# Graph passes of a GNN stack: one tile in 64 fetched row by row by SP and ACT, and a ring of 64 tiles

## The chip, the cores and the metric

The kernel runs on one core of a Trainium2 chip. The metric is device time in microseconds, lower is better, of one launch that computes the whole network. Before the change the median of three runs is 6964.95 us (6962.32 to 6966.19).

## What is computed

A graph of 6250 nodes with 256 features and 106,250 edges (padded to 832 tiles of 128, sorted by destination) goes through a hypergraph convolution block, an LSTM, a graph attention layer and a mixture of experts, each added to its input. The change touches the first block alone, which is this, with the edge list in both roles:

```python
def _hypergraph_conv(x, hei, W, b, num_nodes, num_edges):
    src, he = hei[0], hei[1]
    xw = x @ W.T
    ones = jnp.ones((hei.shape[1],), x.dtype)
    deg_n = jax.ops.segment_sum(ones, src, num_segments=num_nodes)
    deg_e = jax.ops.segment_sum(ones, he, num_segments=num_edges)
    d_inv = jnp.where(deg_n > 0, 1.0 / deg_n, 0.0)
    b_inv = jnp.where(deg_e > 0, 1.0 / deg_e, 0.0)
    edge_feat = b_inv[:, None] * jax.ops.segment_sum(xw[src], he, num_segments=num_edges)
    out = d_inv[:, None] * jax.ops.segment_sum(edge_feat[he], src, num_segments=num_nodes)
    return out + b
...
out = _prelu(_hypergraph_conv(out, hyper_edge_index, W1, b1, ...), prelu_a)
out = _hypergraph_conv(out, hyper_edge_index, W2, b2, ...) + x
return _prelu(out, prelu_a)
```

Both index lists hold the graph's edges in both directions, so the four segment sums run over the same sorted list of destinations: rows of a table are gathered by source and summed by destination.

## The kernel before

Each of the four segment sums is one call of `stage_row_pass` (L198): s1 (kind "edge", which also stores the degrees), s2 ("mid", with bias, activation and the next product with a weight), s3 ("edge") and s4 ("last", with bias, activation, the residual and a layer norm). They run one after the other, since each gathers from the table that the one before has stored.

A pass goes over 832 tiles of 128 edges (`NT`), eight tiles (`JT`) to a group, so 104 groups (`NJ`). A group covers a window of 128 destination nodes that starts at its first destination, given in the constant `window`. The gathered rows lie in a ring of `RT` = 32 tiles (`rows`, one row of 256 floats and a one per partition); the loops of SP, ACT, DVE and PE are written over rounds of the ring, four groups each (`RG`), 26 rounds.

The engines of a pass, each with its own program, in step by semaphores:
- POOL (L306) gathers the 128 rows of one tile by an indirect DMA, 1 KB a row, tile after tile in straight-line code; once in eight tiles it waits until PE has summed the tiles whose slots it will overwrite (`summed`).
- PE waits for the eight tiles of a group (`rows_in`) and sums them with one-hot matrices (L563) into one of four PSUM tiles (`part`); a last product with a selection matrix (L571) carries the sum of the destination that two groups share into the next group's PSUM tile.
- ACT copies a finished group to SBUF (L353, `raw`); in s1 it first waits for the landing of earlier stores (`stored`). In s2 and s4 it also copies transposed blocks (L329), in s2 the product (L335), in s4 it takes a square root (L356) that stands amid DVE's work on the group.
- DVE makes the one-hot matrices (L451) three groups ahead and finishes a group (L408 to L446).
- SP stores the finished group to HBM at the window's start (L287): it waits for the group, and for the landing of the store before (`stored`, L285), because neighbouring windows overlap and must be written in order. In s1 it also stores the group's 128 degrees, four bytes each (L289). In s4 it loads two blocks of node data for a group two ahead (L292). The window starts of a round are loaded into registers at the round's head (`windows`, L263): one load of the values, then an address step and a bounds assertion for each register.

`narrow_or_wide` (L190) picks, by two flags on the chip, one of two programs: the one told of here, and one for graphs whose groups span over 128 destinations, which these inputs don't use. DVE and PE have both programs in a pass, SP and ACT one for both cases.

Of the kernel before, what the change touches and what calls it, by code (L numbers as in the profile page):

```python
# [197 lines left out]
def stage_row_pass(nc, cst, name, kind, table, to, degrees=None, w=None, bias=None, own=None, acc=None):  # L198
# [9 lines left out]
    RT = 2 * TIT  # L208
# [6 lines left out]
    with ExitStack() as ctx:  # L215
# [43 lines left out]
        NV = {"edge": 2, "mid": 4, "last": 10}[kind]  # L259

# [5 lines left out]
        @block.sync  # L266
        def _(sp):
            sp.sem_inc(stored, 2 * per_store)
            if kind == "last":
                first = windows(mybir.EngineType.SP, 0, 2)  # L270
                for b in range(2):
                    for c in range(2):
                        sp.dma_start(at_node[b][:, c, :], own[c][bass.ds(first[b], P), :]).then_inc(node_in[b], 16)

            def round_of(i, last):
                first = windows(mybir.EngineType.SP, RG * i, RG if last else RG + firsts_of)
                for u in range(RG):
                    g, b = RG * i + u, u % 2
                    if kind == "edge":
                        sp.wait_ge(scaled, g + 5)  # L280
                    if kind == "mid":
                        sp.wait_ge(made_out, g + 3)
                    if kind == "last":
                        sp.wait_ge(x1_ready, g + 1)
                    sp.wait_ge(stored, per_store * g + 2 * per_store)  # L285
                    frm = y[b] if kind == "mid" else x[b]
                    sp.dma_start(to[bass.ds(first[u], P), :], frm[:]).then_inc(stored, 16)  # L287
                    if per_store == 32:
                        sp.dma_start(degrees[bass.ds(first[u], P), :], raw[u][:, D:D + 1]).then_inc(stored, 16)  # L289
# [5 lines left out]
            with sp.Fori(0, ROUNDS - 1) as i:  # L295
                round_of(i, False)
            round_of(ROUNDS - 1, True)
            sp.wait_ge(stored, per_store * (NJ + 2))
# [12 lines left out]
        def _(act):  # L311
# [3 lines left out]
            if kind == "mid":  # L315
                act.dma_start(by_block[:], degrees[0:NP_, :].rearrange("(b p) o -> b (p o)", p=P)).then_inc(deg_in, 16)
                act.activation(fill[:], cst["ones"][:, 0:1].to_broadcast([P, NT * H8]), ACT.Copy, scale=-BIG
                               ).then_inc(filled, 1)
                act.wait_ge(filled, 1)
                act.dma_start(cst["runs"].rearrange("(p t) h -> p (t h)", p=P), fill[:]).then_inc(fill_stored, 16)  # L320
# [16 lines left out]
            def round_of(i, opening):  # L337
                first = None
                if kind == "last":
                    first = windows(mybir.EngineType.Activation, 0, 2) if opening else \  # L340
                        windows(mybir.EngineType.Activation, RG * i - 2, RG)
                for u in range(RG):
# [10 lines left out]
                    act.activation(raw[u][:, 0:D + 1], part[u][:, 0:D + 1], ACT.Copy).then_inc(raw_ready, 1)  # L353
# [4 lines left out]
            round_of(0, True)  # L358
            with act.Fori(1, ROUNDS) as i:
                round_of(i, False)  # L360
            first = windows(mybir.EngineType.Activation, NJ - 2, 2) if kind == "last" else None
            for g in range(NJ, NJ + 3):
                if turns and g < NJ + 2:
                    copy_turned(g - 2, g % 2, first and first[g - NJ])
                if kind == "mid":
                    copy_made(g - 3, (g + 1) % 2)
            if kind == "mid":
                act.wait_ge(fill_stored, 16)

        @block.vector  # L370
        def _(dve):
# [23 lines left out]
            def finish(g, u):  # L395
# [12 lines left out]
                link(dve.tensor_scalar(inv[:], raw[u][:, D:D + 1], 1.0, None, ALU.max))  # L408
                dve.sem_inc(inverting, 1)
                link(dve.reciprocal(inv[:], inv[:]))  # L410
                if kind == "edge":
                    dve.wait_ge(stored, per_store * g + per_store)
                    dve.tensor_scalar(x[b][:], raw[u][:, 0:D], inv[:, 0:1], None, ALU.mult).then_inc(scaled, 1)
                    return
# [4 lines left out]
                link(dve.scalar_tensor_tensor(out=x[b][:], in0=raw[u][:, 0:D], scalar=inv[:, 0:1], in1=bias,  # L419
# [91 lines left out]
        def _(pe):  # L511
# [26 lines left out]

            def make_and_turn(g, u, opening=False):
# [5 lines left out]
            def groups_of_tiles():  # L545
# [7 lines left out]
                def round_of(i, opening=False, ending=False):  # L553
                    for u in range(RG):
                        g = RG * i + u
                        for t in range(JT * u, JT * u + JT):
                            if t % G4 == 0:
                                pe.wait_ge(rows_in[t // G4], 16 * G4 * i + 16 * G4)
                            if t == JT * u:
                                pe.wait_ge(onehot_ready, 2 * g + 2)  # L560
                            if t == JT * u + JT // 2:
                                make_and_turn(g, u, opening)
                            ins = pe.matmul(part[u][:, 0:D + 1], onehot[:, u, t % JT, :], rows[:, t, 0:D + 1],  # L563
# [17 lines left out]
            def tiles_alone():  # L581
                if kind == "mid":
                    count_starts()
                with pe.Fori(0, ROUNDS) as i:
                    for t in range(RT):
                        if t % G4 == 0:
                            pe.wait_ge(rows_in[t // G4], 16 * G4 * i + 16 * G4)
# [7 lines left out]
                def round_of(i, opening):  # L595
                    for u in range(RG):
# [5 lines left out]
                        for k in range(2):  # L602
                            pe.transpose(part[u][:, k * P:(k + 1) * P], window[u % 2][:, k, :], cst["ident"][:])
                        pe.matmul(part[u][:, D:D + 1], window[u % 2][:, 2, :], cst["ident"][:, 0:1], start=True,
# [1780 lines left out]
def build(nc, io, out):  # L2385
# [5 lines left out]
    with ExitStack() as ctx:  # L2391
# [10 lines left out]
        cst["loads"] = [("slope", io["prelu_a"].to_broadcast([P, 1])), ("ids", io["srcT"])]  # L2402
# [68 lines left out]
def layout(z):  # L2471
# [16 lines left out]
        "idx": tiles(src), "srcT": np.ascontiguousarray(src.T),  # L2488
        "dstT": np.ascontiguousarray(dst.T),
# [34 lines left out]
```

## Time and profile before

| | us |
|---|---|
| median of three runs | 6964.95 |
| the profiled run | 6960.55 |
| its span, first to last instruction | 6959.0 |
| s1, s2, s3, s4 (about 137 to 1221, to 2289, to 3344, to 4416) | 1084, 1068, 1055, 1072 |
| LSTM, attention and experts together | 2543 |

TensorE's granted clock is 0.811 of full speed over the span. The profile was taken on a single core, so there are no other cores to compare with. Engines are named PE (TensorE), PEld (its weight loads), DVE (VectorE), ACT (ScalarE), POOL (GpSimd), SP (SyncE); a letter q after an engine's name is its queue, that is its instruction stream. L12 is line 12 of the kernel. "a<-b" is output and input by the program's names. Idle time is put down to what ended it; "issue" is time in which an engine waited for nothing that the profile shows. A page stands for the whole execution, so a row that adds up all four passes mixes stages with different limits.

### The profile page before, as it was taken

What the parts mean: (1) busy time and instruction counts of PE and PEld (TensorE: products, weight loads), DVE (VectorE), ACT (ScalarE), POOL (GpSimd) and SP (SyncE); (2) the same over time, 40 slices, a digit from 0 to 9 for tenths busy, and PEclk for the clock granted to TensorE, in tenths of its full rate; (3) what the DMA queues carried; (4) which work ended last, traced back from release to release, by engine and by line L of the source; (5) the groups of instructions that cost most, each with busy time, mean ns of one, the idle gap of its engine ahead of it and who ended that gap; (6) DMA issues with size and microseconds to landing.
All of it is one profiled execution on the core that took longest, in us unless ns stands there. A gap on an engine that the chain in (4) does not pass through costs nothing. (4 is left out here: it accounts for less than half of the span.)

```text
span 6959.0 us, 78135 instructions
## 1 busy us (share of the span) xinstructions
PE 4481.2 (64%) x18874; PEld 3561.0 (51%) x18874; DVE 2729.3 (39%) x7382; ACT 966.5 (14%) x2757; POOL 4430.8 (64%) x4610
## 2 busy tenths in 40 slices
PE   4555554666666556656565555799962777666499
PEld 3444443455555444444444444699842545444387
DVE  3111111222222111111455545322275777777544
ACT  2000000111111000000000000343331111111333
POOL 2777775777777677777777777211134777775545
PEclk8787887788888777787788788899976777778699
DMA  5898987444444344444444444126025555554455
GB/s 144 116 118 117 120 118 96 131 117 117 117 117 118 106 118 118 118 118 118 129 141 143 141 142 142 57 59 172 3 65 141 139 141 142 142 140 116 144 87 88
DMA packets 485563, 820.77 MB, mean 118 GB/s; under 512 B 108459, under 2 KB 344100, under 8 KB 485100
## 3 DMA queue, kind: packets, MB, share of 16 engines
q0 software_dynamic: 223760, 583.20, 38.2%
q1 hardware_dynamic: 261436, 232.51, 10.9%
q10 hardware_dynamic: 200, 3.43, 0.1%
q14 instruction: 135, 1.11, 0.1%
q8 instruction: 32, 0.52, 0.0%
HBM read 649.02 MB, written 170.02 MB: 118 GB/s over the span
## 5 line engine op out<-in xcount | busy, mean ns | idle before, releaser
L306 POOL DMA_INDIRECT s_rows<-table,ids x3328 | 3173.5, 954 | 1130.2 <-issue 976.9
L563 PE MATMUL s_part<-s_rows,s_onehot 128*128 128x257 f32 x6656 | 2193.9, 495 | 1649.3 <-DMA s_rows<-table,ids 1593.6
L563 PEld LDWEIGHTS s_part<-s_rows,s_onehot 128*128 128x128 f32 x6656 | 1628.2, 254 | 2119.4 <-issue 1374.1
L408 DVE TENSOR_SCALAR s_inv<-s_raw 128x1 f32<-128x1 f32 x416 | 63.7, 153 | 2711.8 <-ACT s_raw L353 2711.7
L1426 POOL DMA_INDIRECT at_rows<-h_t,ids x832 | 820.6, 986 | 303.2 <-issue 249.0
L1822 PE MATMUL at_part<-at_rows,at_onehot 128*128 128x264 f32 x1664 | 589.6, 482 | 4.0 <-DVE at_onehot L1639 4.0
L451 DVE TENSOR_TENSOR s_onehot<-s_fixed,rel 128x1024 f32<-128x1024 f32 x416 | 507.3, 1220 | 64.1 <-DVE s_row L446 28.6
L353 ACT ACTIVATE s_raw<-s_part 128x257 f32<-128x257 f32 x416 | 160.7, 386 | 2371.3 <-PE s_part L563 1514.7
L1039 POOL COPY acc<-h 128x125 f32 x160 | 66.7, 417 | 559.3 <-DVE h L1067 559.3
L1822 PEld LDWEIGHTS at_part<-at_rows,at_onehot 128*128 128x128 f32 x1664 | 357.2, 236 | 66.8 <-issue 12.5
L2248 POOL DMA_INDIRECT out<-ex_y,ex_ids x112 | 179.7, 1605 | 164.4 <-DMA out<-ex_y,ex_ids 108.2
L1632 DVE TENSOR_TENSOR at_rows<-at_rows,at_ps_w 128x1024 f32<-128x1024 f32 x208 | 250.7, 1205 | 37.2 <-issue 36.7
L571 PE MATMUL s_part<-s_rows,s_sel 128*128 128x257 f32 x824 | 245.9, 380 | 0.0
L984 PE MATMUL sw_ps<-xs,wih 128*128 x1600 | 189.9, 278 | 1.2 <-PEq L940 1.2
L984 PEld LDWEIGHTS sw_ps<-xs,wih 128*128 128x128 f32 x1600 | 185.6, 195 | 1.4 <-issue 1.4
L1923 POOL DMA_INDIRECT xs_d<-ro_f,ro_pos x98 | 96.9, 989 | 117.2 <-DVE ro_pos L2131 88.3
L571 PEld LDWEIGHTS s_part<-s_rows,s_sel 128*128 128x128 f32 x824 | 156.7, 190 | 21.9
L329 ACT ACTIVATE s_xT<-s_psT 128x256 f32<-128x256 f32 x104 | 39.8, 383 | 811.6 <-PE s_psT L529 811.6
L536 PE MATMUL s_psY<-w,s_xT 128*128 128x256 f32 x416 | 146.7, 490 | 1.9 <-ACT s_y L335 1.9
L1639 DVE TENSOR_TENSOR at_onehot<-at_iota,rel 128x512 f32<-128x512 f32 x208 | 140.4, 675 | 0.0
L1058 DVE TENSOR_TENSOR sw_pr<-gs,qc 128x250 f32<-128x250 f32 x100 | 42.1, 421 | 248.3 <-ACT qc L1021 248.3
L984 PE MATMUL sg_ps<-xs,wih 128*128 x960 | 115.0, 279 | 21.1 <-PEq L1236 21.1
(358 smaller groups left out, 5502.1 us busy)
## 6 DMA issues: line engine op xcount, KB each, us to landing
s_rows<-table,ids POOLq DMA_INDIRECT x3328, 2.8
xs_d<-blank SPq DMA_DIRECT2D x38, 1032.0 KB, 13.2
table<-s_x SPq DMA_DIRECT2D x208, 128.0 KB, 2.6
ex_x<-xs_d SPq DMA_DIRECT2D x60, 258.0 KB, 3.3
table<-s_y SPq DMA_DIRECT2D x104, 128.0 KB
s_at_node<-in_x SPq DMA_DIRECT2D x104, 128.0 KB, 2.8
s_at_node<-xn_d SPq DMA_DIRECT2D x104, 128.0 KB, 3.1
x_d<-s_x SPq DMA_DIRECT2D x104, 128.0 KB
```

Of the source, the lines that this page charges most:

```text
L306: pool.indirect_dma_start(rows[:, t % RT, 0:D], None, table[0:NP_, :], bass.IndirectOffsetOnAxis(cst["ids"][:, t:t + 1], 0)).then_inc(rows ...
L353: act.activation(raw[u][:, 0:D + 1], part[u][:, 0:D + 1], ACT.Copy).then_inc(raw_ready, 1)
L451: dve.tensor_tensor(onehot[:, u % OG], iota.unsqueeze(1).to_broadcast([P, JT, P]), cst["rel"][:, 1, bass.ds(JT * g, JT)].unsqueeze(2).to_b ...
L536: ins = pe.matmul(psY[:, 0:D], turned_x[b][:, k, :], w[:, k, :], start=(k == 0), stop=(k == 1))
L563: ins = pe.matmul(part[u][:, 0:D + 1], onehot[:, u, t % JT, :], rows[:, t, 0:D + 1], start=False, stop=(t == JT * u + JT - 1))
L571: pe.matmul(part[(u + 1) % 4][:, 0:D + 1], sel[:, (u + 1) % OG, :], rows[:, t, 0:D + 1], start=True, stop=False).then_inc(summed, 1)
L984: pe.matmul(ps[u][half][:, q * C:(q + 1) * C], wih[:, kk, col:col + P], xs[:, kk, bass.ds(step, 1), :].rearrange("p a c -> p (a c)"), star ...
L1426: pool.indirect_dma_start(rows[:, t % AHEAD, :], None, table, bass.IndirectOffsetOnAxis(cst["ids"][:, t:t + 1], 0)).then_inc(rows_in[t % A ...
L1632: dve.tensor_tensor(rv[:, :, 0:D].rearrange("p t (h d) -> p t h d", h=H8), rv[:, :, 0:D].rearrange("p t (h d) -> p t h d", h=H8), ps_w[:, ...
L1639: dve.tensor_tensor(onehot[:, t:t + G4, :], iota.unsqueeze(1).to_broadcast([P, G4, P]), rel[:, bass.ds(TIT * n + t, G4)].unsqueeze(2).to_b ...
L1822: ins = pe.matmul(part[k][:, 0:W], onehot[:, t, :], row, start=(t % JT == 0), stop=False)
L2248: pool.indirect_dma_start(out, bass.IndirectOffsetOnAxis(ids[u][:, c:c + 1], 0), y[u][:, c, :], None, compute_op=ALU.add).then_inc(added[u ...
```

## The change

The ring becomes 64 tiles (`RT`), and a round eight groups, 13 rounds. POOL leaves out the last tile of every round, 13 gathers in each pass. The 128 rows of that tile are fetched by single DMAs of 1 KB: 84 by SP in chunks of 12, 44 by ACT in chunks of eight (the last has four). Each chunk loads the rows' numbers from a new constant (`row_ids`) into registers and issues one DMA for each. SP puts a chunk ahead of the store of a group, ACT one behind its copy of a group; the first chunk of a round waits until PE has summed the whole round before (`summed`). PE waits for all 128 rows ahead of that tile.

With it come: buffers that were counted by the group of a round are now taken modulo four; the fill that s2 stores in the `runs` table is a sixteenth as wide in SBUF and goes out in 16 DMAs from ACT instead of one; SP and ACT now also hold both programs of `narrow_or_wide` and test two flags in each pass; one more constant is loaded at the start.

```diff
-    RT = 2 * TIT
+    RT = 4 * TIT
...
-            fill = m.sb(f"{name}_fill", [P, NT * H8])
+            fill = m.sb(f"{name}_fill", [P, NT // 2])
...
+        row_in = [m.sem(f"{name}_row_in{q}") for q in range(2)]
+        BY_SP, SP_ROWS, ACT_ROWS = 84, 12, 8
+        SP_LAG = 3 if kind == "mid" else 1
+
+        def load_rows(eng, eng_type, q, i, at, n):
+
+            src = nc.values_load_multi_w_load_instructions(cst["row_ids"][0:1, bass.ds(P * i + at, n)],
+                                                           engines=[eng_type], min_val=0, max_val=NP_ - 1)[1]
+            for k in range(n):
+                eng.dma_start(rows[at + k:at + k + 1, RT - 1, 0:D], table[bass.ds(src[k], 1), :]
+                              ).then_inc(row_in[q], 16)
+
+        def sp_rows(sp, i, c):
+            if SP_ROWS * c < BY_SP:
+                if c == 0 and not (isinstance(i, int) and i == 0):
+                    sp.wait_ge(summed, RT * i + RT)
+                    sp.sem_inc(issue, 1)
+                load_rows(sp, mybir.EngineType.SP, 0, i, SP_ROWS * c, SP_ROWS)
+
+        def act_rows(act, i, c):
+            at = BY_SP + ACT_ROWS * c
+            if at < P:
+                if c == 0 and not (isinstance(i, int) and i == 0):
+                    act.wait_ge(summed, RT * i + RT)
+                    act.sem_inc(issue, 1)
+                load_rows(act, mybir.EngineType.Activation, 1, i, at, min(ACT_ROWS, P - at))
...
-            def round_of(i, last):
+            def round_of(i, last, alone):
                 first = windows(mybir.EngineType.SP, RG * i, RG if last else RG + firsts_of)
                 for u in range(RG):
                     g, b = RG * i + u, u % 2
+                    ahead = (u + SP_LAG) // RG
+                    if not alone and not (last and ahead):
+                        sp_rows(sp, i + ahead, (u + SP_LAG) % RG)
                     if kind == "edge":
                         sp.wait_ge(scaled, g + 5)
...
+            def program(joint):
+                alone = joint == 1
...
+                    for c in range(SP_LAG):
+                        sp_rows(sp, 0, c)
+                with sp.Fori(0, ROUNDS - 1) as i:
+                    round_of(i, False, alone)
+                round_of(ROUNDS - 1, True, alone)
+                sp.wait_ge(stored, per_store * (NJ + 2))
...
+            narrow_or_wide(cst, sp, program)
...
+                if t % RT == RT - 1:
+                    continue
                 pool.indirect_dma_start(rows[:, t % RT, 0:D], None, table[0:NP_, :],
                                         bass.IndirectOffsetOnAxis(cst["ids"][:, t:t + 1], 0)
                                         ).then_inc(rows_in[t % RT // G4], 16)
...
-                act.dma_start(cst["runs"].rearrange("(p t) h -> p (t h)", p=P), fill[:]).then_inc(fill_stored, 16)
+                for q in range(2 * H8):
+                    act.dma_start(cst["runs"].rearrange("(p t) h -> p (t h)", p=P)[:, q * NT // 2:(q + 1) * NT // 2], fill[:]
+                                  ).then_inc(fill_stored, 16)
...
+                    ahead = (u + 1) // RG
+                    if not alone and not (ending and ahead):
+                        act_rows(act, i + ahead, (u + 1) % RG)
...
+            def rows_loaded(i):
+                for q, n in enumerate((BY_SP, P - BY_SP)):
+                    pe.wait_ge(row_in[q], 16 * n * i + 16 * n)
...
                             if t % G4 == 0:
-                                pe.wait_ge(rows_in[t // G4], 16 * G4 * i + 16 * G4)
+                                by_pool = G4 - 1 if t + G4 == RT else G4
+                                pe.wait_ge(rows_in[t // G4], 16 * by_pool * i + 16 * by_pool)
                             if t == JT * u:
                                 pe.wait_ge(onehot_ready, 2 * g + 2)
+                            if t == RT - 1:
+                                rows_loaded(i)
...
+        cst["row_ids"] = m.sb("row_ids", [1, NT // (4 * TIT) * P], I32)
```

## Rows read from the trace of the kernel before

**Rows 1.** Costliest groups: count; busy us, mean ns; idle before, its releaser.

```profile
...
L306 POOL DMA_INDIRECT s_rows<-table,ids x3328 | 3173.5, 954 | 1130.2 <-issue 976.9
...
```

**Rows 2.** View by stretch of the four passes, columns named in its head.

```profile
...
core 0: us, PE busy (x) PEld busy (x) DVE busy (x) ACT busy (x) POOL busy (x), PEclk, DMA share, GB/s
130.00:1220.00 1090.00, 598.23 (x1878) 464.41 (x1876) 199.72 (x523) 40.94 (x106) 788.51 (x832) 0.79 0.85 114
1220.00:2293.00 1073.00, 694.63 (x2501) 548.36 (x2501) 306.02 (x745) 114.48 (x313) 797.08 (x835) 0.83 0.41 118
2293.00:3345.00 1052.00, 627.65 (x1872) 484.16 (x1872) 197.52 (x520) 40.18 (x104) 785.72 (x831) 0.79 0.40 117
3345.00:4420.00 1075.00, 611.46 (x2080) 473.89 (x2080) 534.21 (x1458) 101.26 (x312) 802.20 (x832) 0.80 0.49 140
...
```

**Rows 3.** Waits in the first pass: us, times, longest us.

```profile
...
ACT s_raw L353 <- DMA deg_d<-s_raw: 849.5, 86, 15.7
...
PE s_part L563 <- DMA s_rows<-table,ids: 437.5, 95, 12.0
...
POOL s_rows L306 <- PE s_part L563: 3.0, 10, 0.3
...
```

**Rows 4.** Waits of SP's queue, one row of each pass.

```profile
...
SPq L287 <- DMA deg_d<-s_raw: 712.7, 98, 10.9
...
SPq L285 <- ACT s_y L335: 907.1, 100, 47.1
...
SPq L285 <- DVE s_x L413: 898.9, 100, 18.9
...
SPq L285 <- DVE s_x L434: 785.5, 100, 17.7
...
```

**Rows 5.** Timeline of POOL at the first pass's end: start, us, instruction, idle.

```profile
...
1176.79 0.95 POOL L306 DMA_INDIRECT s_rows<-table,ids  x1 [0.30 <-issue]
1178.04 0.95 POOL L306 DMA_INDIRECT s_rows<-table,ids  x1 [0.30 <-issue]
1221.52 0.95 POOL L306 DMA_INDIRECT s_rows<-table,ids  x1 [42.53 <-PEq L512]
...
```

**Rows 6.** Line L263, 3518 to 3521: duration ns min/median/max, first and last start.

```profile
...
L263 SPq FUSED_REGOPS  x6: 147/147/161, 3519.0 to 3520.3; - x6
...
L263 ACTq FUSED_REGOPS  x4: 147/150/152, 3518.6 to 3519.3; - x4
...
L263 ACTq TENSOR_LOAD <-window x1: 905/905/905, 3517.7 to 3517.7; - x1
L263 SPq TENSOR_LOAD <-window x1: 714/714/714, 3518.2 to 3518.2; - x1
...
```

**Rows 7.** Timeline of SP in the fourth pass, one group: start, us, instruction.

```profile
...
3509.76 0.35 SPq L287 DMA_DIRECT2D x_d<-s_x  x1
3510.29 0.34 SPq L292 DMA_DIRECT2D s_at_node<-in_x  x1
3510.73 0.40 SPq L292 DMA_DIRECT2D s_at_node<-xn_d  x1
...
```

**Rows 8.** Line L289, degree stores: duration ns; then issue to landing.

```profile
...
L289 SPq DMA_DIRECT2D deg_d<-s_raw x104: 332/332/2995, 157.5 to 1212.9; - x104
...
DMA to landing us min/median/max: 7.1/9.5/11.8
```

**Rows 9.** Line L292, the fourth pass's loads: issue to landing.

```profile
...
DMA to landing us min/median/max: 2.6/2.9/3.6
```

**Rows 10.** Tile deg_d: ACT's one load of it, duration ns min/median/max.

```profile
...
L316 ACTq DMA_DIRECT2D s_by_block<-deg_d x1: 599/599/599, 1220.7 to 1220.7; - x1
...
```

**Rows 11.** Timeline of PE in the fourth pass: start, us, instruction, count.

```profile
...
3510.43 1.90 PE L563 MATMUL s_part<-s_rows,s_onehot 128*128 128x257 f32 x8
3512.16 0.60 PE L571 MATMUL s_part<-s_rows,s_sel 128*128 128x257 f32 x2
...
```

**Rows 12.** Line L193, SP's test of the two flags in a later stage.

```profile
...
L193 SPq TENSOR_LOAD <-wide x2: 267/277/287, 6435.7 to 6436.4; - x2
...
```

More of the change, by code:

```diff
@@ L293, in round_of, with sp_rows_alone @@
                                          ).then_inc(node_in[b], 16)
[L295 to L298, printed above, removed]
+            def program(joint):
+                alone = joint == 1
+                if alone:
+                    with sp.Fori(0, ROUNDS) as i:
+                        sp.wait_ge(summed, RT * i + RT)
+                        for c in range(RG):
+                            sp_rows_alone(i, c)
+                else:
+                    for c in range(SP_LAG):
[4 more added lines that the diff above has]
+                sp.wait_ge(stored, per_store * (NJ + 2))
+            def sp_rows_alone(i, c):
+                if SP_ROWS * c < BY_SP:
+                    load_rows(sp, mybir.EngineType.SP, 0, i, SP_ROWS * c, SP_ROWS)
+            narrow_or_wide(cst, sp, program)
         @block.gpsimd
@@ L352, in round_of @@
                     act.sem_inc(issue, 1)
-                    act.activation(raw[u][:, 0:D + 1], part[u][:, 0:D + 1], ACT.Copy).then_inc(raw_ready, 1)
+                    act.activation(raw[u % 4][:, 0:D + 1], part[u % 4][:, 0:D + 1], ACT.Copy).then_inc(raw_ready, 1)
                     if kind == "last":
@@ L356, in round_of, with program, finish_rounds @@
                         act.activation(std[:], var[:], ACT.Sqrt).then_inc(std_ready, 1)
[L358 to L366, printed above, removed]
+                    ahead = (u + 1) // RG
+                    if not alone and not (ending and ahead):
+                        act_rows(act, i + ahead, (u + 1) % RG)
+            def program(joint):
+                alone = joint == 1
+                if alone:
+                    with act.Fori(0, ROUNDS) as i:
+                        act.wait_ge(summed, RT * i + RT)
+                        for c in range(RG):
+                            act_rows(act, i, c)
+                else:
+                    act_rows(act, 0, 0)
+                round_of(0, True, alone)
+                with act.Fori(1, ROUNDS - 1) as i:
+                    round_of(i, False, alone)
+                round_of(ROUNDS - 1, False, alone, True)
+                finish_rounds()
+            def finish_rounds():
+                first = windows(mybir.EngineType.Activation, NJ - 2, 2) if kind == "last" else None
+                for g in range(NJ, NJ + 3):
+                    if turns and g < NJ + 2:
+                        copy_turned(g - 2, g % 2, first and first[g - NJ])
+                    if kind == "mid":
+                        copy_made(g - 3, (g + 1) % 2)
+            narrow_or_wide(cst, act, program)
             if kind == "mid":
-                act.wait_ge(fill_stored, 16)
+                act.wait_ge(fill_stored, 32 * H8)
         @block.vector
@@ L407, in finish @@
                     dve.wait_ge(scaled, g + 4)
-                link(dve.tensor_scalar(inv[:], raw[u][:, D:D + 1], 1.0, None, ALU.max))
+                link(dve.tensor_scalar(inv[:], raw[u % 4][:, D:D + 1], 1.0, None, ALU.max))
                 dve.sem_inc(inverting, 1)
@@ L418, in finish @@
                     dve.wait_ge(stored, 16 * g + 16)
-                link(dve.scalar_tensor_tensor(out=x[b][:], in0=raw[u][:, 0:D], scalar=inv[:, 0:1], in1=bias,
+                link(dve.scalar_tensor_tensor(out=x[b][:], in0=raw[u % 4][:, 0:D], scalar=inv[:, 0:1], in1=bias,
                                               op0=ALU.mult, op1=ALU.add))
@@ L602, in round_of @@
                         for k in range(2):
-                            pe.transpose(part[u][:, k * P:(k + 1) * P], window[u % 2][:, k, :], cst["ident"][:])
-                        pe.matmul(part[u][:, D:D + 1], window[u % 2][:, 2, :], cst["ident"][:, 0:1], start=True,
+                            pe.transpose(part[u % 4][:, k * P:(k + 1) * P], window[u % 2][:, k, :], cst["ident"][:])
+                        pe.matmul(part[u % 4][:, D:D + 1], window[u % 2][:, 2, :], cst["ident"][:, 0:1], start=True,
                                   stop=True).then_inc(group_done, 1)
```

20 lines of the change are left out of this document (12 added, 8 removed).

## The prediction

> **What bounds the kernel now.** I read the page's list of costliest groups first. POOL's gather at L306 stands on top: 3328 gathers of 0.954 us, and of 1130.2 us idle before them 976.9 are "issue", 0.3 to a gather, so that little is left for waiting on other engines [rows 1]. The view by stretch then splits the four passes: each has 832 gathers in about 1050 to 1090 us, POOL is busy in about 790 of these, PE in 600 to 690, and the DMA share is 0.85 in the first pass but 0.40 to 0.49 in the others [rows 2]. So the first pass differs from the rest. The waits say how: there ACT's copy of a finished group (L353) waits 849.5 us for the landing of the degree store, in 86 of 104 groups, while POOL waits for PE only 3.0 us [rows 3]. SP's own waits agree: in the first pass it waits 712.7 us for that landing; in the second, third and fourth it waits 907.1, 898.9 and 785.5 us, each in 100 waits, for the group it is to store, so about 9.1, 9.0 and 7.9 us of a group are free on SP [rows 4]. POOL's timeline closes the argument: the last gather of the first pass starts at 1178.04 and POOL then stands 42.53 us until the next pass may begin, against a gather every 1.25 us before [rows 5]. Hence two bounds:
> - second to fourth pass: POOL, 1.25 us a tile, 10.0 a group of 8 tiles, 80.1 a stretch of 64 tiles;
> - first pass: the chain store, degree landing, next store. The 104 degree stores run from 157.5 to 1212.9, 10.25 us a group, and one lands in 9.5 us [rows 8]. 64 tiles take 82.0 us there. A faster POOL buys nothing.
>
> **What the change takes away.** 13 gathers a pass at 1.25 us is 16.3 us, and in three passes 49 us (65 in all four, but the first isn't POOL's). The deeper ring by itself is worth little: it removes waits of POOL for PE, and the first pass shows those at 3.0 us [rows 3].
>
> **What it adds on SP.** In each round of 64 tiles SP issues 84 rows in seven chunks of 12, one ahead of a store; chunk 0 waits until PE has finished the whole previous round, because the slot of tile 63 is only then free. A chunk loads 12 registers and then issues 12 DMAs. From the nearest rows:
> - the load: one took 0.71 us for six registers on SP and 0.91 for four on ACT [rows 6]; I take 0.9.
> - the registers: six address steps start between 3519.0 and 3520.3, 0.26 each [rows 6]; 12 are 3.1.
> - the DMAs: where a DMA has an address step of its own the next starts 0.53 later (3509.76 to 3510.29), where it shares one, 0.44 later (to 3510.73) [rows 7]. Each row has an own address; I take 0.52, 12 are 6.25.
>
> Together 10.25 us a chunk. Low bound, with 0.44 a row and 0.71 for the load: 9.1. High: with 0.53 and 0.91 it is 10.4, and 10.8 if one chunk in six meets a stall of the kind that one degree store shows (2.995 us against 0.332 [rows 8]). This exceeds the 9 us that SP has free in a group.
>
> What is queued behind a chunk is the store of a finished group, and behind the chunk's wait all of SP. The chunks are also a loop of their own: PE ends a round, SP issues chunks 0 to 6 with six stores and one load of window starts between them, the last rows land, PE sums tile 63 and carries over, and only then may the next chunk 0 start. POOL can't shorten that loop, it can only run ahead in the 63 other slots. Its length, against 80.1 before:
> - third pass: 7 x 10.25 = 71.75, six stores at 0.6 = 3.6 (0.52 from start to start where two follow each other), the load of eight window starts 0.9 + 8 x 0.26 + 0.3 = 3.3, landing 2.5 (2.6 to 3.6 for loads of 128 KB [rows 9], less for 1 KB), PE 1.1 (four tiles 1.90, the carry 0.60 [rows 11]): 82.25, so +2.15.
> - second pass: two more window starts, 82.75, +2.65.
> - fourth pass: each store comes with two loads, 1.5 a group [rows 7], ten window starts: 71.75 + 9.0 + 3.8 + 2.5 + 1.1 = 88.15, +8.05.
> - first pass: here the loop isn't what counts, but that a chunk sits between the degree store and the next one. A link was 10.25; with a chunk it is 10.25 + 1.05 for the two issues = 11.3, since the landing (9.5) now passes beneath the chunk. Seven links, the window load 3.3 and one free link of 10.25: 92.65 against 82.0, +10.65.
>
> Twelve of the thirteen rounds have such a loop (the first one's rows start with the pass): +26, +32, +97 and +128. The first rounds of the last three passes gain 1.25 each, -4.
>
> **The rest.** ACT's 44 rows come in chunks of eight. With 0.91 for the load, 8 x 0.23 for registers (four address steps start between 3518.6 and 3519.3 [rows 6]) and 0.53 to 0.80 a row (SP's spacing, or that plus what the one ACT issue of [rows 10], 0.599, is longer than SP's 0.33) a chunk is 7 to 9, five and a half of them 38 to 50 us a round. They lie beside SP's 71.75, so I cost them at nothing; without that cover the round would be ACT's, which needs chunks of over 13 us. Both programs now test a second flag after the pass, 0.7 us from load to load [rows 12], on SP at the end of four passes: +3. The constant's own load is one more issue, +0.5. The fill of s2 becomes shorter on ACT and its store turns into 16; both are done while the first gathers come in: 0, or some us if not. PE's two waits at tile 63 are part of the loop above.
>
> Sum: 26 + 32 + 97 + 128 - 4 + 3 = +282 on the profiled run of 6960.55, 7242; the median of the runs is 4.4 above that run, less than the sum's own error. I say 7240. A chunk longer by 1 us costs 84 x 4 = 336 us, so the time hangs on this one price: at 9.6 the same sum gives 7045, at 10.8 7425.
>
> **A rule weighed.** The price of a row's issue is taken from stretches in which SP alone issues [rows 7]; no row shows SP and ACT issuing many DMAs at once, and the sum above has no term for it.
> The Trainium skill, "Perfetto Trace Analysis", section DMA Instruction — HWDGE, says that the two sequencers that issue such DMAs share one block that makes the descriptors, and that an instruction takes a lock on it before it goes on. By that rule ACT's issues would not be free beside SP's but add to them; no run here shows that yet, and what it would give is the end of the third rival.
>
> **Rivals.**
> 1. The rows are hidden (faster). If registers and issues overlap so that a chunk takes under 8.7 us, SP stays inside its free time in the second and third pass [rows 4], the loop of all three later passes falls below 78.8 and POOL's 63 gathers set the pace: -16.3 in each, -49 in all. The first pass then still pays the round in which the window load comes on top of a chunk (8 + 1.05 + 3.3 = 12.35 against 10.25, 12 times, +25); at 6 us not even that. 6940 at a chunk of 8, 6915 at 6. It turns at 8.7, where gains and losses leave -12. For it: POOL's bound is plain [rows 1, 2]. Against it: the registers and issues are read on SP's own in-order stream [rows 6, 7], and 12 x 0.44 are already 5.3.
> 2. Only the first pass loses. At a chunk of 9.1, the low bound, the second and third pass gain 16 each, the fourth is even, the first loses 38: 6970, no change; up to 9.6, 7045.
> 3. Rows cost more than stores: stalls, or the two issuers in each other's way. From a chunk of 10.8 upward, over 7425. If each of ACT's 44 issues a round held SP up for the 0.33 that an issue takes [rows 8], that would be 14.5 us a round and, in 12 rounds of four passes, 700 on top of the sum: 7940. This is where the skill's shared block would lead.
> 4. The change doesn't do what it says: fewer gathers buy no time because PE paces the later passes, and the rows are hidden too. Near 6960. Against it: PE is busy in only 611 to 695 of some 1050 to 1075 us [rows 2].
>
> **How the numbers follow.** Forecast (chunk 9.6 to 10.8, 7045 to 7425): 0.62. Rival 1 (6910 to 6955): 0.15. Rival 2 (6955 to 7045): 0.10. Rival 3: 0.11, of it 0.04 the shared block. Rival 4: 0.02. Leaving out rival 3 and little of rival 1, the range is 6915 to 7430. About 0.2% (14 us) is what can be told from no change: faster 0.15, same 0.06 (rival 4 and the lower end of rival 2), slower 0.79.
>
> **What the profile after would show.** SP's timeline: the distance of twelve row issues, 0.52 each, and of chunk starts within a group, 10.25 and more. POOL: 819 gathers a pass, with a new wait for PE's sums that recurs once in 63; PE: a new wait for the rows at tile 63. First pass: link of degree stores 11.3 in seven of eight. Lengths by stretch: about +128, +32, +26, +97. If POOL shows no new wait and the last three passes are shorter by 16, rival 1 holds; if row issues take 0.7 us or more wherever ACT issues too, rival 3 does. What would make me wrong most simply: a chunk that isn't 10 us.

## The result, and the profile after

| | before | after |
|---|---|---|
| median of 8 runs | 6962.11 us (6958.03 to 6972.04) | 7139.08 us (7126.94 to 7154.25) |
| ratio, 95% interval | | 1.0252 (1.0241 to 1.0264) |
| profiled run, its span | 6960.55, 6959.0 | 7150.26, 7148.7 |
| first pass, from its first gather to the next pass's | 1084.3 | 1226.6 (+142.3) |
| second | 1068.3 | 1071.9 (+3.6) |
| third | 1054.6 | 1041.6 (-13.0) |
| fourth, to its last store | 1069.5 | 1122.9 (+53.4) |

The kernel is slower by 2.5%, 177 us between the medians and 190 between the profiled runs. Three quarters of it lie in the first pass, the rest in the fourth; the third is shorter. The view by stretch of the profile after has the four passes, with the columns of [rows 2]:

```profile
...
138.10:1364.70 1226.60, 551.05 (x1872) 438.77 (x1872) 197.78 (x524) 40.51 (x105) 776.19 (x820) 0.72 0.70 101
1364.70:2436.60 1071.90, 670.97 (x2501) 528.10 (x2501) 302.66 (x738) 106.03 (x313) 780.37 (x820) 0.82 0.41 119
2436.60:3478.20 1041.60, 608.25 (x1872) 468.84 (x1872) 199.84 (x524) 40.26 (x104) 775.98 (x820) 0.80 0.41 119
3478.20:4601.10 1122.90, 621.49 (x2078) 485.94 (x2078) 530.52 (x1453) 90.76 (x309) 783.90 (x819) 0.77 0.46 134
...
```

The work is the same in each (PE's counts differ by none or a few from [rows 2], POOL has one gather in 64 less); POOL's 776 to 784 us of work are spread over a longer time in the first and fourth pass. On the page POOL's gathers answer to [rows 1]:

```profile
...
L353 POOL DMA_INDIRECT s_rows<-table,ids x3276 | 3116.4, 951 | 1313.0 <-issue 940.5
...
```

52 gathers less, but 183 us more idle time before them. The waits of the first pass, as in [rows 3] (L353 has become L402 for ACT's copy, L637 for PE's sums):

```profile
...
ACT s_raw L402 <- DMA deg_d<-s_raw: 1043.1, 93, 21.6
...
PE s_part L637 <- DMA s_rows<-table: 296.1, 12, 29.2
...
POOL s_rows L353 <- PE s_part L645: 101.4, 22, 16.7
...
```

ACT still waits for the degree stores, longer than before (849.5 us there); new are PE's waits for the single rows, once a round and up to 29.2 us long, and POOL's for PE, 101.4 where it had 3.0. So POOL, once ahead by a whole ring, is held back: the single rows come too late. What SP waits for answers to [rows 4], here the first, third and fourth pass:

```profile
...
SPq L316 <- DMA deg_d<-s_raw: 87.4, 18, 8.4
...
SPq L316 <- DMA table<-s_x: 17.3, 11, 2.1
...
SPq L316 <- DMA x_d<-s_x: 4.6, 10, 0.9
...
```

These are the longest rows of each pass. All of SP's waits together fall from 911, 938 and 824 us to 127, 38 and 13. SP is busy from one end of a pass to the other; it is the new bound in the first, the second and the fourth, and at the edge in the third. Its pieces are in the line views of the loads of row numbers (L266) and of the rows (L269), duration in ns (least, median, most):

```profile
...
L266 SPq TENSOR_LOAD <-row_ids x364: 748/936/1845, 138.0 to 4586.2; - x182
L266 ACTq TENSOR_LOAD <-row_ids x312: 482/722/1123, 138.1 to 4579.1; - x156
...
L269 SPq DMA_DIRECT2D s_rows<-table x4368: 10/228/2013, 142.4 to 4594.9; - x199
...
L269 ACTq DMA_DIRECT2D s_rows<-table x2288: 217/219/542, 140.6 to 4582.0; - x191
...
```

A row of one partition takes SP 0.228 us to issue, not the 0.33 to 0.35 of a store of 128 partitions [rows 7, 8]. SP's timeline of one turn of the first pass's loop shows how the pieces stand together:

```profile
...
688.12 0.38 SPq L316 DMA_DIRECT2D table<-s_x  x1
688.68 0.38 SPq L318 DMA_DIRECT2D deg_d<-s_raw  x1
696.41 0.33 SPq L316 DMA_DIRECT2D table<-s_x  x1
696.92 0.33 SPq L318 DMA_DIRECT2D deg_d<-s_raw  x1
702.06 4.81 SPq L269 DMA_DIRECT2D s_rows<-table  x12
707.21 0.39 SPq L316 DMA_DIRECT2D table<-s_x  x1
707.78 0.43 SPq L318 DMA_DIRECT2D deg_d<-s_raw  x1
720.56 4.83 SPq L269 DMA_DIRECT2D s_rows<-table  x12
725.76 0.38 SPq L316 DMA_DIRECT2D table<-s_x  x1
726.67 0.38 SPq L318 DMA_DIRECT2D deg_d<-s_raw  x1
731.35 4.81 SPq L269 DMA_DIRECT2D s_rows<-table  x12
736.52 0.39 SPq L316 DMA_DIRECT2D table<-s_x  x1
...
```

Twelve rows take 4.8 us from the first to the end of the last (0.41 from start to start); from one store to the next it is 10.8 us where a chunk lies between (725.76 to 736.52), 8.3 where none does (688.12 to 696.41), and 18.55 where the loop turns back (707.21 to 725.76). In that last stretch SP does something that the timeline can't show. The line view of the loop's own instructions (L334) in the same stretch, with the first and last start in the last two numbers:

```profile
...
L334 SPq COMPARE_BRANCH  x1: 45/45/45, 708.3 to 708.3; - x1
L334 SPq FUSED_REGOPS  x1: 59/59/59, 713.6 to 713.6; - x1
...
```

The branch back starts at 708.3 and lasts 0.05 us; the loop's first instruction starts at 713.6, 5.2 us later, and the list of SP's waits has none there. Before, the same two were 0.1 to 0.26 us apart. The loop runs twelve times and so turns back eleven times in a pass. Added up over these turns the gaps are 64.9, 31.0, 29.6 and 38.7 us in the four passes: 164 us of SP's time that my sum didn't have. The page's queue for instructions grew with it, from 135 packets to:

```profile
...
q14 instruction: 499, 4.09, 0.2%
...
```

One of its packets lies in the gap itself, as the DMA view of 708.3 to 713.6 shows:

```profile
...
q14 instruction: 1, 0.01, 0.4%
...
```

It is so at every turn. Over the traces of both kernels and of all experiments, each of the 422 turns of SP's and ACT's loops in these passes that took over 2 us has a packet of this queue between the branch and the first instruction, and none of the 886 that took under 0.3 us has one. So in the gap SP waits for instructions that have to be fetched.

The same is paid where SP jumps over the other program of `narrow_or_wide` at a pass's end: 2.4 to 2.8 us each time, with such a packet. From the landing of the last store to the next pass's first gather it is now 5.2 us behind the first pass and 4.6 behind the third, where it was 1.5 and 1.3.

### The profile page after: what moved, and what is told of

The parts are those of the page before. It is cut to its first block and busy times, and to the rows that moved or that the text cites. A ratio compares the mean times of both kernels' runs of the same rounds, so it can differ in the third digit from the quotient of the medians.

```text
span 7148.7 us, 111991 instructions
## 1 busy us (share of the span) xinstructions
PE 4394.5 (61%) x18874; PEld 3501.3 (49%) x18874; DVE 2727.3 (38%) x7382; ACT 950.5 (13%) x2757; POOL 4369.5 (61%) x4558
## 5 line engine op out<-in xcount | busy, mean ns | idle before, releaser
L353 POOL DMA_INDIRECT s_rows<-table,ids x3276 | 3116.4, 951 | 1313.0 <-issue 940.5
L637 PE MATMUL s_part<-s_rows,s_onehot 128*128 128x257 f32 x6656 | 2089.3, 475 | 1321.7 <-DMA s_rows<-table,ids 781.5
L637 PEld LDWEIGHTS s_part<-s_rows,s_onehot 128*128 128x128 f32 x6656 | 1583.6, 245 | 1725.7 <-issue 1071.1
L402 ACT ACTIVATE s_raw<-s_part 128x257 f32<-128x257 f32 x416 | 160.6, 386 | 2443.5 <-PE s_part L637 1384.5
L645 PE MATMUL s_part<-s_rows,s_sel 128*128 128x257 f32 x824 | 295.8, 446 | 244.5 <-DVE s_sel L521 244.5
L645 PEld LDWEIGHTS s_part<-s_rows,s_sel 128*128 128x128 f32 x824 | 180.5, 224 | 289.4 <-issue 238.3
L596 PE MATMUL s_psT<-ident,s_row 128*128 128x128 f32 x208 | 57.5, 370 | 314.2 <-DVE s_row L513 314.2
L596 PEld LDWEIGHTS s_psT<-ident,s_row 128*128 128x128 f32 x208 | 30.1, 178 | 348.1 <-DVE s_row L513 341.8
```

Of the source, the lines that this page charges most:

```text
L402: act.activation(raw[u % 4][:, 0:D + 1], part[u % 4][:, 0:D + 1], ACT.Copy).then_inc(raw_ready, 1)
L637: ins = pe.matmul(part[u % 4][:, 0:D + 1], onehot[:, u % OG, t % JT, :], rows[:, t, 0:D + 1], start=False, stop=(t == JT * u + JT - 1))
L645: pe.matmul(part[(u + 1) % 4][:, 0:D + 1], sel[:, (u + 1) % OG, :], rows[:, t, 0:D + 1], start=True, stop=False).then_inc(summed, 1)
```

## The experiments

They ran with the kernel before beside them, which took 6939 us at the median in all but three of them (the ring with SP's loop made longer, and both kernels once more) and 7018 beside those, where it had 6962 above. Between 6962 and 7018 what differs is the first pass, as the last experiments show; the other stages agree within some 6 us. The kernel before has no trace beside the runs at 6939. The record gives the chip number 2 for the first four experiments and 1 for all others, those at 6939 and those at 7018 alike, so it is not shown that another chip makes the difference. Every verdict is a ratio to the kernel before in the same set of runs. The lengths of passes are read as in the table above.

### The ring without the single rows

```diff
-                if t % RT == RT - 1:
-                    continue
...
-                    load_rows(...)          # on SP and on ACT
-                                rows_loaded(i)
```

> The changed kernel with the ring of 64 tiles, rounds of eight groups, the split fill and both programs on SP and ACT, but every tile gathered by POOL: no rows fetched singly. Theory (all of the loss comes from the single rows and the longer programs they make): 6962 +- 15 us, first pass 1084, no long gap where SP's loop turns back (0.3 us or less). Rival (the deeper ring itself costs the first pass, because POOL's gathers crowd the degree stores): 7050 or more, with the first pass near 1180.

Measured: 6951.84 us, ratio 1.0012 (1.0003 to 1.0022); passes of 1067, 1076, 1055 and 1069. The ring, the longer rounds, the split fill and the second flag together cost at most 0.2%, and the first pass isn't stretched. The loss comes with the rows. The theory holds.

### The first pass, then also the fourth, back on POOL

```diff
+        single = name in ('s2', 's3', 's4')      # second kernel: ('s2', 's3')
...
-            if SP_ROWS * c < BY_SP:
+            if single and SP_ROWS * c < BY_SP:
```

> Single rows in the second, third and fourth pass only; the first pass gathers all its tiles on POOL. Theory (the first pass loses 142 of the 190 us by itself): about 7000 us, first pass back at 1084, the others as in the changed kernel (1072, 1042, 1123). Rival (what the first pass loses is part of a cost that the program pays anyway): over 7060.

Measured: 6984.52 us, ratio 1.0069 (1.0051 to 1.0086); passes 1066, 1070, 1055 and 1114. Against 1.0252 for the whole change, the first pass carries 1.8% of the 2.5%.

> Single rows in the second and third pass only. Theory (these two are POOL's and gain about 13 or break even, the fourth loses 53): 6950 +- 10 us, second pass 1072, third 1042, fourth back at 1070. Rival (the third pass is shorter in the changed kernel only because the pass before ends later): 6965 or more.

Measured: 6936.43 us, ratio 0.9993 (0.9983 to 1.0002); passes 1065, 1068, 1056, 1068. With the fourth pass back on POOL the loss is gone, but no gain appears: the third pass is 1056 here and 1055 in the run before, not 1042. The part of the theory that gave it 13 us of gain falls. From turn to turn its rounds last 80.2 and 80.6 us in these two runs and 79.1 in the changed kernel, against POOL's 78.9: SP's loop stands so close to POOL's pace that the gain comes in one program and not in another. SP's turn is not the difference, as it takes 2.6 to 2.8 us in all three. In a round of these two runs SP's 84 row issues take 0.7 us more than in the changed kernel and the registers of the window starts 0.9 more, the registers of the rows 0.6 less; why is not shown.

### Row numbers loaded without their checks

```diff
             src = nc.values_load_multi_w_load_instructions(cst["row_ids"][0:1, bass.ds(P * i + at, n)],
-                                                           engines=[eng_type], min_val=0, max_val=NP_ - 1)[1]
+                                                           engines=[eng_type], min_val=0, max_val=NP_ - 1,
+                                                           skip_runtime_bounds_check_because="...")[1]
```

> The changed kernel, but the row numbers are loaded into registers without the two instructions of each register that check them; the same 128 DMAs a round. Theory (SP's chunk decides): the chunk goes from 9.2 to about 6.1 us, SP's loop from some 500 to some 330 instructions; the third and fourth pass fall to POOL's pace (1042 and 1055), the second to 1060, and the first keeps only the round in which the loop turns back and the window load stand before a chunk, 2 to 5 us in each of 12 rounds (1110 to 1145): 6950 to 6990. Rival (the landing of the rows, or the queues that the 128 small DMAs share with the degree stores, decides): the first pass stays near 1220 and the time near 7130.

Measured: 6889.50 us, ratio 0.9920 (0.9903 to 0.9937): faster than both kernels, though the same 128 DMAs a round are issued. SP's chunk went from 9.2 to 6.1 us; its loop, which has 496 to 534 instructions in the changed kernel's trace, has 328 to 366 here. It is 60 us below the range that was expected; some 20 of that is the kernel before, faster in this set of runs, and the rest lies in the first pass (1067 us and not 1110 or more), where the loop turned back in 0.23 us in this program. The view by stretch of this run:

```profile
...
139.40:1206.00 1066.60, 600.60 (x1872) 464.59 (x1872) 198.07 (x524) 40.41 (x105) 776.32 (x820) 0.78 0.83 115
1206.00:2260.90 1054.90, 690.30 (x2501) 544.64 (x2501) 302.54 (x738) 109.23 (x313) 783.49 (x819) 0.83 0.41 120
2260.90:3302.00 1041.10, 609.68 (x1872) 471.51 (x1872) 198.85 (x524) 40.26 (x104) 775.60 (x819) 0.79 0.41 118
3302.00:4351.70 1049.70, 622.46 (x2078) 481.90 (x2078) 537.13 (x1454) 95.48 (x309) 788.31 (x819) 0.81 0.50 143
...
```

Against the ring without rows the first pass is the same (1066.6 to 1067.1) and the other three are 21, 14 and 19 us shorter, where 16 was POOL's share. That settles two things: with SP out of the way the last three passes are POOL's and the first isn't, and what the change loses is SP's time, not the landing of the rows or their DMAs. How much of it is the chunk and how much the turn this run can't tell, since in the first and the third pass the loop now turns in 0.2 us as well; the next one separates them for the first pass.

> As no_asserts, but the first pass gathers all its tiles on POOL. Theory (the first pass is bound by its degree stores, not by POOL, so 13 fewer gathers buy nothing there): first pass 1067, total as no_asserts, 6889 +- 8. Rival (the first pass too gains by fewer gathers): 6900 or more. Other rival (rows still cost the first pass something): 6880 or less.

Measured: 6894.86 us, ratio 0.9933 (0.9917 to 0.9950), first pass 1067. The two ratios overlap: in the first pass 13 gathers less buy nothing, and rows that are hidden cost nothing.

### The same chunk in a longer loop

```diff
                 load_rows(sp, mybir.EngineType.SP, 0, i, SP_ROWS * c, SP_ROWS)
+                for _ in range(24):
+                    sp.wait_ge(stored, 1)
```

> As no_asserts, but with 24 waits that are already fulfilled behind each of SP's chunks: 168 more instructions in SP's loop, which brings it back to the length that it has in the changed kernel, while a chunk grows by little (about 0.7 to 1.2 us, to some 7). Theory (the gap where SP's loop turns back comes with the length of the loop, and the first pass pays it): gaps of 2.5 to 5.5 us in all four passes, first pass 1110 to 1145 where it was 1067, the others within 8 us of before: 6930 to 6970. Rival (the gap comes from the checks, or costs nothing): gaps of 0.3 us in the first and third pass as in no_asserts, or gaps without a longer first pass: under 6905.

Measured: 6938.75 us, ratio 0.9993 (0.9984 to 1.0003). The gain of the kernel without checks is spent, by 168 waits a round that wait for nothing (84 instructions in the trace, so SP's loop has 412 to 450 of these, still short of the changed kernel's 496 to 534), with a chunk of 6.1 us as before. First pass and the turn at 665.8 (the view by stretch, then the line of the loop):

```profile
...
139.40:1260.20 1120.80, 555.19 (x1872) 440.29 (x1872) 198.15 (x524) 40.43 (x105) 776.25 (x820) 0.74 0.78 110
...
```

```profile
...
L340 SPq COMPARE_BRANCH  x1: 53/53/53, 665.8 to 665.8; - x1
L340 SPq FUSED_REGOPS  x1: 59/59/59, 670.4 to 670.4; - x1
...
```

The gap is about 4.5 us here, 5.8 in the mean of the first pass's eleven turns and 2.9 to 3.3 in the others; the kernel without the padding has 0.2 in the first and the third pass, and 2.8 and 3.4 in the second and the fourth. The first pass grew by 54 us (1066.6 to 1120.8), the other three by 1, 1 and -3, as SP has time left there. In the first pass only the step from store to store that holds the turn grew, from 10.9 to 16.4 us in the mean; the other seven changed by 0.6 or less, so the waits themselves cost next to nothing. So the gap comes with a longer loop, and it is worth about 50 us of the first pass's loss by itself.

### The same length without any single row

```diff
                     ahead = (u + SP_LAG) // RG
+                    for _ in range(56 if not alone else 0):
+                        sp.wait_ge(stored, 1)
```

> As ring_only (no single rows, no row numbers loaded in the passes), but with 448 waits that are already fulfilled in each round of SP's loop. Theory (a loop of this length is fetched anew each time it turns back, whatever is in it): a gap of 2.5 to 5.5 us at the turn in all four passes, some 200 to 250 more packets on the instruction queue, and almost no time, since SP waits for most of a group anyway and only the first pass, where gap, window load and waits exceed the landing of a degree store, may lose up to 2 us a round: 6950 to 6980. Rival (the gap comes from the row DMAs that SP still has under way): gaps of 0.3 us.

Measured: 7054.22 us, ratio 1.0054 (1.0034 to 1.0074), and 331 packets on the instruction queue where the ring alone had 152; the traced loop has 284 to 322 instructions. One turn of the first pass:

```profile
...
L339 SPq COMPARE_BRANCH  x1: 53/53/53, 601.6 to 601.6; - x1
L339 SPq FUSED_REGOPS  x1: 59/59/59, 609.3 to 609.3; - x1
...
```

7.6 us between branch and first instruction, and no row DMA in the passes: the rival falls. The cost is 0.4% over the ring alone, at the upper end of what I expected, most of it in the first pass (1165.5 us beside 1141.0 for the kernel before in that set of runs). The packets grew by 179, less than expected, and one pass of the four missed the gap. The third pass had a gap of only 0.24 us, with nearly the same loop as the second (2.9): length alone doesn't decide. The same shows on ACT. Its loop of 301 traced instructions in the second pass turned slowly in the changed kernel, and quickly in the kernel whose first pass is POOL's; with the fourth pass's 310 it was the other way round. Here the second pass of the changed kernel and the fourth of that other one:

```profile
...
L420 ACTq COMPARE_BRANCH  x1: 55/55/55, 1538.6 to 1538.6; - x1
L420 ACTq FUSED_REGOPS  x1: 50/50/50, 1541.5 to 1541.5; - x1
...
```

```profile
...
L425 ACTq COMPARE_BRANCH  x1: 50/50/50, 3768.4 to 3768.4; - x1
L425 ACTq FUSED_REGOPS  x1: 68/68/68, 3771.2 to 3771.2; - x1
...
```

2.9 and 2.7 us; the fast ones, 0.2 us, belong to loops with the same instructions at another place in the program. In all runs no traced loop of 276 instructions or fewer had such a gap at its usual turn, every one of 380 or more had it, and between them it went both ways.
The Trainium skill, "Runtime: NRT & Kernel Launch", section Instruction fetch mechanics, says that most engines (PE is another case) hold 512 instructions in two blocks of 256, and that a taken branch whose target lies outside these two must fetch it before going on. By that rule a loop that is longer than one block may or may not fit, by where it starts, and one that is longer than two never does; the runs agree, and the packets in the gaps fit a fetch, but where the blocks lie no trace shows.

### Rows moved between SP and ACT

```diff
-        BY_SP, SP_ROWS, ACT_ROWS = 84, 12, 8
+        BY_SP, SP_ROWS, ACT_ROWS = 56, 8, 12      # second kernel: 98, 14, 8
```

> The changed kernel with its checks, but 56 rows on SP in chunks of eight and 72 on ACT in chunks of twelve. Theory (in the first three passes SP's chunk decides, and ACT's rows lie beside it): SP's chunk 6.3 us, ACT's 8.3; first pass 1070 to 1110, second 1055 to 1070, third 1042. In the fourth ACT also has some 5.4 us of waits and copies a group: six chunks of 8.3, eight groups of 5.4 and the window load are 96 us a round against 80, about 1250: near 7090 in all. Rival (SP's part does not decide; the rows together do): the first pass stays near 1220, the fourth near 1120.

Measured: 7218.82 us, ratio 1.0399 (1.0381 to 1.0416). First and fourth pass, one turn of SP's loop, and what ACT's engine waits for in the fourth (in the row with "issue" its queue issues rows meanwhile):

```profile
...
138.40:1262.50 1124.10, 542.05 (x1872) 431.29 (x1872) 198.10 (x524) 40.30 (x105) 776.42 (x819) 0.75 0.77 110
...
3355.90:4678.40 1322.50, 641.12 (x2078) 503.71 (x2078) 526.34 (x1453) 89.05 (x309) 785.17 (x819) 0.74 0.40 114
...
```

```profile
...
L337 SPq COMPARE_BRANCH  x1: 45/45/45, 673.8 to 673.8; - x1
L337 SPq FUSED_REGOPS  x1: 59/59/59, 682.6 to 682.6; - x1
...
```

```profile
...
ACT acc L381 <- issue: 742.6, 76, 15.8
ACT s_std L408 <- DVEq L512: 459.5, 103, 6.0
...
```

With a chunk of 6.2 us the second and third pass are POOL's (1053, 1041) and the first falls to 1124, 14 above what I expected, with a turn of 8.8 us here and 7.7 in the mean. The fourth became ACT's: 102.3 us a round, and 1322 in all, 70 more than expected. ACT has 8.6 us a chunk, its waits of 4.5 for DVE in every group, and now a slow turn too (2.8).

> The changed kernel with its checks, but 98 rows on SP in chunks of 14 and 30 on ACT. Theory (SP's loop sets the round in the first and fourth pass and stands at the edge in the other two): a chunk of 10.5 us, 1.3 longer; seven of them a round and twelve rounds add about 100 us to each pass: 7480 to 7560. Rival (only the first pass hangs on SP): 7240.

Measured: 7994.86 us, ratio 1.1519 (1.1497 to 1.1541), passes 1420, 1286, 1266 and 1337. Far over the expectation, for a reason that the line of the loads shows:

```profile
...
L267 SPq TENSOR_LOAD <-row_ids x364: 1172/1559/4295, 137.5 to 5429.5; - x182
L267 ACTq TENSOR_LOAD <-row_ids x208: 1493/1929/2455, 137.6 to 5388.3; - x104
...
```

A load went from 0.94 us to 1.56 at the median on SP, and on ACT, for the same eight numbers, from 0.72 to 1.93. So a chunk takes 11.6 to 11.8 us, not 10.5. The law that was under test held: 2.5 us more in a chunk made the rounds of the second, third and fourth pass 17.2, 18.0 and 16.4 us longer, about seven times as much. All four passes hang on SP from there on.

### Both kernels once more, beside the last experiment

> The kernel before, once more on the chip of the experiments. Theory (the first pass is paced by the degree stores, and their pace differs a little between chips): the first pass 1060 to 1068 us instead of 1084, the other three within 5 us of 1068, 1055 and 1070: 6935 to 6945. Rival (the ring of 64 is what shortens the first pass to 1067 in the runs here): the first pass 1080 or more.

> The changed kernel, once more on the chip of the experiments. Theory: 1.025 of before, about 7110, with the first pass near 1210, the second at 1072, the third between 1042 and 1056 (its loop stands at the edge of POOL's pace) and the fourth at 1115 to 1123. Rival (the loss hangs on the chip): under 7080.

Measured: the kernel before 7007.73 us in the profiled run, the changed one 7186.06, ratio 1.0243 (1.0224 to 1.0261). First passes:

```profile
...
139.80:1280.80 1141.00, 612.27 (x1872) 473.30 (x1872) 200.13 (x524) 40.20 (x105) 788.16 (x832) 0.77 0.82 108
...
```

```profile
...
137.80:1395.90 1258.10, 564.65 (x1872) 448.36 (x1872) 199.28 (x524) 40.32 (x105) 776.29 (x820) 0.71 0.71 98
...
```

Neither the theory nor the rival of the first can be judged by it, since the kernel before was slower here than beside the other experiments: its first pass takes 1141.0 us, not 1084, while the other three are 1066, 1055 and 1064. Its degree stores land in 10.0 us at the median, where they landed in 9.5 before [rows 8]; over 104 of them that is most of the 57 us. That the ring of 64 shortens the first pass stays unsupported. If the 22 us between the profiled 6961 and 6939 lie in the first pass, it was about 1062 beside the ring's 1067, by this estimate. The change itself costs the same as at first: +117 in the first pass, +6, -12 and +57 in the others.

## Why the prediction came out as it did, point by point

**What bounds the kernel.** Right, and now shown: once SP's chunk is short, the last three passes shrink by 14 to 21 us and the first by nothing.

**SP becomes the bound.** Right in the first and fourth pass; [rows 4] had said how much room there was. In the second its round is 81.1 us, 2 over POOL's, and the pass lost 4 us where 32 were forecast; in the third it came out at POOL's pace, 79.1, and the pass gained 13 where a loss of 26 was forecast.

**The price of a chunk.** This is the step that failed: the 0.52 us for each row, taken between 0.44 and 0.53 from transfers of 128 partitions [rows 7]. A DMA of one partition is issued in 0.228 us instead of 0.33 to 0.40, and a row costs 0.41, below my low end; SP's twelve registers (3.25 us, estimated 3.1) and the load (0.92 to 1.12 at the median of a pass, estimated 0.9) were near. The chunk is 9.2 us, not 10.25. Put into my own sum this would give +40 in the first pass, -16 in the second and third, +8 in the fourth, and 6980 in all.

**What the sum lacked.** It had nothing for the loop's turn. I counted what SP issues, 84 rows with their registers, and not that its loop grows from 32 to 54 traced instructions to about 500. The gap costs 2.7 to 5.9 us in the mean of each pass's eleven turns; in the first pass it alone is worth about 50 us, by the padded kernel. In the third pass a round is 79.1 us, of which seven chunks are 64.7; the 14.4 that remain were 10.5 in my sum, and the turn is 2.7 of the difference. In the first pass a store's own instructions take 1.6 of the 10.8 us between two stores, not 1.05. So its 142 us, close to the 128 of the forecast, are made up otherwise: a step with a chunk takes 10.9 us in the mean, not 11.3, and the one with the turn 18.8, not 14.6. The +3 for the second flag was too small as well, as the jump over the other program costs 2.4 to 2.8 us at the end of each pass. These errors lean against that of the chunk: 7240 was 101 us too high, where the right chunk alone would have made it 160 too low. That the time came so near is in part luck.

**ACT's rows at nothing.** Right for this split, and the limit of 13 us a chunk was wrong: in the fourth pass 8.6 us make ACT the bound, because its copies wait for DVE between the chunks.

**The rivals.** The first one, rows hidden and POOL as the bound, is what happens without the checks: 6889 beside 6939, at a chunk of 6.1. Its turning point, 8.7, didn't meet the gap at the turn. The second, only the first pass loses, had the third pass right and a chunk near the 9.2 that was measured, but the first pass lost 142 us and not 38, and the fourth 53. For the third, the two issuers in each other's way, there is no sign: the median of a row's issue is 0.228 us on SP and 0.219 on ACT, and SP's rows follow each other by 0.42 us in the mean both where ACT issues meanwhile and where it doesn't. Of SP's 4368 row issues 988 overlap one of ACT's, and their median is 0.228 us like that of the others.
The Trainium skill, "Perfetto Trace Analysis", section DMA Instruction — HWDGE, has an instruction wait for a lock on a shared block; in these issues no such wait shows.

## What to carry to other kernels

Before a queue is given work in its idle time, count the instructions it must run for each transfer, and the length of the loop that they make: here 24 checking instructions a chunk cost more than what the change was to save, and a loop of some 500 instructions paid 2.7 to 5.9 us each time it turned back, because its beginning had to be fetched again. Price an issue from a transfer of the same shape, since one partition and 128 aren't the same. And ask of each stage separately whether it waits for the engine that is relieved; the first pass never did, and had the most to lose.

## What was not expected of the hardware

- A loop's turn on SP or ACT took 0.1 to 0.27 us in short loops and, where a packet of the instruction queue fell into it, 2.5 to 3.6 us (medians of the runs), in the first pass 5.0 to 8.1, where the DMA engines' share is 0.55 to 0.79. That the busy DMA engines make it longer was not tried.
- Loading eight numbers into ACT's registers took 0.72 us from a start that is a multiple of four numbers (84 + 8c) and 1.93 from one that is not (98 + 8c). The two kernels differ in nothing else for these loads, but other starts were not tried by themselves.
- Checking a register takes 0.25 us on SP (the registers of a chunk 3.21 us with checks and 0.17 without), so the checks of 12 are 3.0 us, a third of a chunk.
- The first pass of one kernel differs by 57 us between two sets of runs, with all other stages within 6.
